# C decayed before the product, carried part accumulated in PSUM on the diagonal part (Mamba-2 block and MLP, one core)

## The diff under test

Before, ACT writes exp(A_cumsum) into e2, each head's in its own 64 partitions; VectorE multiplies e2 by S times C out of PSUM; POOL (VectorE for a group's last tile) adds that to yt. After, ACT writes exp(A_cumsum) of each head on all 128 partitions into a tile per head, POOL multiplies both by C, and PE accumulates S times decayed C on the diagonal part in pd, with 24 products of 64 rows in place of 12 of 128. VectorE reads pd once, after that. POOL's order in a tile changes too.

```diff
@@ PE: diag, off
                         mm = e.matmul(pd[h * HD:(h + 1) * HD, c, :], xs[:, c, h * HD:(h + 1) * HD], L[:, h, c, :],
-                                      start=True, stop=True)
+                                      start=(c % CPB == 0), stop=False)
...
                 e.wait_ge(rec, done(5 * (n + 1)))
+                e.wait_ge(cts_ok, done(n + 1))
                 for b in range(BATCH):
                     for c in range(NST):
-                        t = (b * CPB + c + 1) * P
-                        mm = e.matmul(pw_st[:, b, c, :], S[:, b, c, :], CT[:, t:t + P], start=True, stop=True)
+                        t = b * CPB + c + 1
+                        for h in range(HPT):
+                            mm = e.matmul(pd[h * HD:(h + 1) * HD, t, :], S[:, b, c, h * HD:(h + 1) * HD], CTs[h][:, t, :],
+                                          start=False, stop=(c == NST - 1))
@@ PE: wait_turn
-                    e.wait_ge(e2_off, done(n0 + k))
+                    e.wait_ge(rec, done(5 * (n0 + k)))
@@ ACT
-            def decay_start(n):
-                e.wait_ge(e2_free, done(n))
+            def decay_start(n, q=None):
+                e.wait_ge(pe_off, done(n))
+                if q is not None:
+                    e.wait_ge(pe_out, done(q))
+                    e.wait_ge(ysum_ok, done(q))
                 for h in range(HPT):
-                    d = slice(h * HD, (h + 1) * HD)
-                    a = e.activation(e2[d, :, :].rearrange("p (b c) n -> p b (c n)", b=BATCH)[:, :, P:LEN],
-                                     Ab[d, h, :].rearrange("p (b t) -> p b t", b=BATCH)[:, :, P:LEN], ACT.Exp)
+                    a = e.activation(CTs[h][:, :, :].rearrange("p (b c) n -> p b (c n)", b=BATCH)[:, :, P:LEN],
+                                     Ab[:, h, :].rearrange("p (b t) -> p b t", b=BATCH)[:, :, P:LEN], ACT.Exp)
@@ DVE
-                e.wait_ge(pe_diag, done(n + 1))
+                e.wait_ge(pe_off, done(n + 1))
                 e.wait_ge(y_ok, done(n))
                 e.scalar_tensor_tensor(yt[:, :], xT[:, :], D_sb[:, ds(n, 1)], pd[:, :, :].rearrange("p c n -> p (c n)"),
                                        ALU.mult, ALU.add).then_inc(y_diag, 1)
...
-            def y_carried(n):
-                e.wait_ge(pe_off, done(n + 1))
-                e.wait_ge(e2_ok, done(n + 1))
-                ev = e2[:, :, :].rearrange("p (b c) n -> p b c n", b=BATCH)[:, :, 1:CPB, :]
-                e.tensor_tensor(ev.rearrange("p b c n -> p b (c n)"), ev.rearrange("p b c n -> p b (c n)"),
-                                pw_st.rearrange("p b c n -> p b (c n)"), ALU.mult).then_inc(e2_off, 1)
...
                     recur(n)
+                    silu_z(n + 1, j)
                     y_direct(n)
-                    silu_z(n + 1, j)
                     silu_x(m, n + 1)
-                    y_carried(n)
@@ DVE: gate_last
-                e.tensor_tensor(yv, yv, ev, ALU.add).then_inc(y_add, 1)
@@ POOL
-            def summed(n):
...
-                e.tensor_tensor(yk, yk, ev, ALU.add).then_inc(y_add, 1)
...
+            def c_decayed(n, g):
+                e.wait_ge(e2_ok, done(n + 1))
+                e.wait_ge(c_ok, done(g + 1))
+                for h in range(HPT):
+                    ev = CTs[h][:, :, :].rearrange("p (b c) n -> p b (c n)", b=BATCH)[:, :, P:LEN]
+                    i = e.tensor_tensor(ev, ev, CT[:, :].rearrange("p (b t) -> p b t", b=BATCH)[:, :, P:LEN], ALU.mult)
+                i.then_inc(cts_ok, 1)
...
                 low_z(m0 + 2)
                 x_decayed(e, n0)
-
-                def tile(j, decayed=True):
+                c_decayed(n0, g)
+                low_x(m0 + 3)
+
+                def tile(j, end=False):
                     m, n = m0 + 1 + j, n0 + j
-                    low_x(m + 1)
                     exponents(n)
                     low_z(m + 1)
                     low_o(n - 1, j - 1)
-                    summed(n - 1)
-                    if decayed:
+                    if not end:
                         x_decayed(e, n)
+                    c_decayed(n, g)
+                    if not end:
+                        low_x(m + 2)
                     gated(n - 1, j - 1)
```

More of the change, by code:

```diff
@@ L118, in build @@
         y = sb("y", [P, TPG, TOK], stack=mix)
+        carry = ExitStack()
+        sb("y_hi_0", [P, TPG, P], F32R, stack=carry)
+        CTs1 = sb("CTs1", [P, CH, P], stack=carry)
+        carry.close()
         y_hi = sb("y_hi", [P, 2, TPG, P], F32R, stack=mix)
@@ L156, in build @@
         pw = ctx.enter_context(nc.psum_tensor("pw", [P, CH, P], F32))
+        CTs = (e2, CTs1)
         pw_st = pw[:, 0:BATCH * NST, :].rearrange("p (b c) n -> p b c n", b=BATCH)
@@ L229, in build @@
         y_diag = sem("y_diag_written")
-        e2_off = sem("carried_part_ready")
         ylo_ok = sem("y_lo_ready")
@@ L243, in build @@
         wexp_ok = sem("state_decay_exponent_ready")
-        y_add = sem("y_summed")
         y_ok = sem("y_gated")
-        e2_free = sem("e2_free")
+        cts_ok = sem("C_decayed_ready")
         rstd_ok = sem("rstd_ready")
@@ L573, in group @@
                 e.wait_ge(ms_ok, done(g * CH))
-                e.wait_ge(e2_off, done(n0))
+                e.wait_ge(rec, done(5 * n0))
                 e.wait_ge(dt_cp, done(4))
@@ L624, in group @@
                 e.wait_ge(wo_lo_ok, done(n + 1))
-                e.wait_ge(e2_off, done(n + 1))
                 e.wait_ge(y_diag, done(n + 1))
@@ L748, in tanh_c @@
                 e.wait_ge(tapsc, done(3 * (g + 1)))
-                e.wait_ge(pe_off, done(g * TPG))
+                e.wait_ge(cts_ok, done(g * TPG))
+                e.wait_ge(pe_g, done(g))
                 e.activation(CT[:, :], u[:, :], ACT.Tanh).then_inc(th_c, 1)
@@ L913, in group @@
                     tanh_x(m + 1, (g + 1) * CH - 1)
-                    decay_start(n)
+                    decay_start(n, (g + 1) * CH)
             with e.Fori(0, GROUPS - 1) as g:
@@ L970, in _ @@
             for s in (h_lo_ok, wdt_lo_ok, par_ok, sp, dt_cp, taps, tapsc, x_ok, c_ok, z_ok, btok_ok, g_ok, xs_ok, rec,
-                      gl_ok, y_diag, e2_off, ylo_ok, ylo_early, m_blo, m_flo, ysum_ok, ms_ok, acc_ok, ln_st, ln_mv, ln_ve, ln_ok, m_xlo, m_m1, m_m3,
+                      gl_ok, y_diag, ylo_ok, ylo_early, m_blo, m_flo, ysum_ok, ms_ok, acc_ok, ln_st, ln_mv, ln_ve, ln_ok, m_xlo, m_m1, m_m3,
                       m_m2, m_si, m_g, m_glo, m_r):
@@ L1058, in y_direct @@
                                        ALU.mult, ALU.add).then_inc(y_diag, 1)
-            def y_carried(n):
-                e.wait_ge(pe_off, done(n + 1))
-                e.wait_ge(e2_ok, done(n + 1))
-                ev = e2[:, :, :].rearrange("p (b c) n -> p b c n", b=BATCH)[:, :, 1:CPB, :]
-                e.tensor_tensor(ev.rearrange("p b c n -> p b (c n)"), ev.rearrange("p b c n -> p b (c n)"),
-                                pw_st.rearrange("p b c n -> p b (c n)"), ALU.mult).then_inc(e2_off, 1)
-            def gate_last(n):
-                yv = yt[:, :].rearrange("p (b t) -> p b t", b=BATCH)[:, :, P:LEN]
-                ev = e2[:, :, :].rearrange("p (b c) n -> p b (c n)", b=BATCH)[:, :, P:LEN]
-                e.wait_ge(e2_off, done(n + 1))
-                e.tensor_tensor(yv, yv, ev, ALU.add).then_inc(y_add, 1)
-                e.wait_ge(y_add, done(n + 1))
+            def gate_last(n):
+                e.wait_ge(y_diag, done(n + 1))
                 e.tensor_tensor(y[:, TPG - 1, :], y[:, TPG - 1, :], yt[:, :], ALU.mult).then_inc(y_ok, 1)
@@ L1244, in group @@
                     silu_x(m, n + 1)
-                y_carried(n)
                 gate_last(n)
                 if not last:
+                    e.wait_ge(x_ok, done(m + 1))
                     prepare_early(g)
@@ L1273, in group @@
                         norm1(c - 1)
-                if not last:
-                    e.wait_ge(ysum_ok, done((g + 1) * CH))
-                    e.sem_inc(e2_free, 1)
                 if last:
@@ L1360, in _ @@
         def _(e):
-            for s in (c_half, wx_lo_ok, wz_lo_ok, wo_lo_ok, xsd_ok, acol_ok, wexp_ok, y_add, y_ok, e2_free, rstd_ok, ln_r, m_lo1,
+            for s in (c_half, wx_lo_ok, wz_lo_ok, wo_lo_ok, xsd_ok, acol_ok, wexp_ok, y_ok, cts_ok, rstd_ok, ln_r, m_lo1,
                       m_lo3, m_lo2, m_z):
@@ L1390, in exponents, with gated @@
                                 ALU.subtract).then_inc(wexp_ok, 1)
-            def summed(n):
-                e.wait_ge(y_diag, done(n + 1))
-                e.wait_ge(e2_off, done(n + 1))
-                yk = yt[:, :].rearrange("p (b t) -> p b t", b=BATCH)[:, :, P:LEN]
-                ev = e2[:, :, :].rearrange("p (b c) n -> p b (c n)", b=BATCH)[:, :, P:LEN]
-                e.tensor_tensor(yk, yk, ev, ALU.add).then_inc(y_add, 1)
[L1399 to L1403, removed]
+            def c_decayed(n, g):
[5 more added lines that the diff above has]
+                i.then_inc(cts_ok, 1)
+            def gated(n, k):
```

(3 more changed lines are left out.)

## What the kernel has to compute

```python
zxbcdt = hidden_states @ in_proj_w.T            # gate, xBC, dt
xBC = silu(conv(xBC)); x, B, C = split(xBC)     # causal, 4 taps
Gm = einsum("bcihn,bcjhn->bhcij", C, B)
Y_diag = einsum("bhcij,bcjhd->bcihd", Gm * L, xs)          # L = exp(segment_sum(A dt))
states = einsum("bckhn,bhck,bckhd->bchdn", B, decay_states, xs)
# states are carried from chunk to chunk (new_states), then
state_decay = exp(A_cumsum)
Y_off = einsum("bckhn,bchdn,bhck->bckhd", C, states, state_decay)
y = (Y_diag + Y_off) + D_res
y = y * silu(gate); y = y * rsqrt(mean_of_group(y*y) + eps) * norm_w
x = layernorm(x + y @ out_proj_w.T)
# then a gated MLP with LoRA and a second layernorm
```

## The kernel as it stood

| | |
|---|---|
| median of 3 runs | 1820.05 us |
| the profiled execution | 1820.41 us, span 1818.6 us |
| TensorE, weight loads | 97% and 81% busy |
| VectorE, ScalarE, POOL | 77%, 62%, 40% busy |
| granted TensorE clock, mean | 0.991 |
| POOL gating pass, L1405, 128x1024 | 2392 ns, 55 times |
| VectorE carried product, L1064, 128x768 | 947 ns, 64 times |
| VectorE adding it at a group's end, L1072 | 958 ns, 8 times |
| PE idle before L490 and before L540 | 3.2 us and 13.3 us in all |

### Its profile

The page is one execution under the profiler, slowest core; times in us unless marked ns, Lnnn a source line. Parts: engine busy times, 40 slices in busy tenths (PEclk is TensorE's granted clock), DMA queues, the critical chain, the costliest instruction groups (busy, mean ns, idle before and its releaser), DMA issues.

```text
span 1818.6 us, 32926 instructions
## 1 busy us (share of the span) xinstructions
PE 1763.6 (97%) x10359; PEld 1480.6 (81%) x10359; DVE 1392.7 (77%) x1503; ACT 1127.5 (62%) x2125; POOL 721.1 (40%) x696
## 2 busy tenths in 40 slices
PE   6999999999999999999999999999999999799998
PEld 5788788888888888878887888888887887678877
DVE  7788868886888778886888688877888688874444
ACT  3788638873788368854887388827885488332221
POOL 1356225541555136512662156414661356323310
PEclk8999999999999999999999999999999999899999
DMA  4233113220232022301331133202330233102201
GB/s 161 97 117 103 42 37 118 103 76 25 90 121 98 6 83 107 121 17 52 110 115 58 35 98 105 97 6 96 112 104 22 71 100 107 45 16 81 78 19 41
DMA packets 58054, 140.42 MB, mean 77 GB/s; under 512 B 7120, under 2 KB 18672, under 8 KB 49840
## 3 DMA queue, kind: packets, MB, share of 16 engines
q1 hardware_dynamic: 58032, 140.13, 23.1%
HBM read 137.49 MB, written 2.62 MB: 77 GB/s over the span
## 4 chain that ended last, share of the span: by engine, by line
PE 75%; issue 11%; DVE 8%; POOL 4%; ACT 1%; SPq 0%; DMA 0%; DVEq 0%; POOLq 0%; ACTq 0%
PE pz L433 7%; PE pz L435 7%; PE pz L434 7%; PE px L433 7%; PE px L435 7%; PE px L434 7%; PE pd L510 6%; PE pw L520 4%; PE pw L499 4%; PE pd L533 4%; PE pd L535 4%; PE pd L534 4%; PE pw L490 3%; DVE ysum L1093 2%; DVE u L982 1%
## 5 line engine op out<-in xcount | busy, mean ns | idle before, releaser
L765 ACT ACTIVATE L<-Ab,a_col 128x128 f32<-128x128 f32 x1024 | 306.9, 388 | 13.4 <-POOL a_col L1385 5.8
L982 DVE SCALAR_TENSOR_TENSOR u<-px,convx,u 128x1022 f32<-128x1022 f32 (+2 forms) x216 | 276.1, 1278 | 26.0 <-DVE u L982 10.0
L433 PE MATMUL pz<-hT_hi,wz_hi 128*128 128x512 f32 (+1 forms) x664 | 272.6, 410 | 0.9 <-DVE u L982 0.9
L433 PE MATMUL px<-hT_hi,wx_hi 128*128 128x512 f32 (+1 forms) x664 | 268.0, 404 | 0.4 <-DVE u L982 0.4
L435 PE MATMUL px<-hT_hi,wx_lo 128*128 128x512 f32 (+1 forms) x664 | 261.5, 394 | 0.0
L435 PE MATMUL pz<-hT_hi,wz_lo 128*128 128x512 f32 (+1 forms) x664 | 260.9, 393 | 0.0
L434 PE MATMUL pz<-hT_lo,wz_hi 128*128 128x512 f32 (+1 forms) x664 | 259.7, 391 | 0.0
L434 PE MATMUL px<-hT_lo,wx_hi 128*128 128x512 f32 (+1 forms) x664 | 259.5, 391 | 0.0
L1018 DVE TENSOR_TENSOR L<-L,G 128x1024 f32<-128x1024 f32 x128 | 168.5, 1355 | 89.8 <-ACT L L777 89.8
L533 PE MATMUL pd<-wo_hi,y_hi 128*128 128x512 f32 x512 | 205.0, 400 | 4.1 <-DVE y_lo L1081 4.1
L294 POOL TENSOR_TENSOR xsd<-xs,w_st 128x384 f32<-128x384 f32 x126 | 102.2, 832 | 252.8 <-DVE xs L1024 252.8
(11 more groups left out here) (166 smaller groups left out, 3649.5 us busy)
## 6 DMA issues: line engine op xcount, KB each, us to landing
Ab<-acum_scr SPq DMA_DIRECT2D x64, 1024.0 KB, 4.6
wx_raw<-in_wpair SPq DMA_DIRECT2D x73, 256.0 KB, 3.0
wz_raw<-in_wpair SPq DMA_DIRECT2D x73, 256.0 KB, 3.1
wo_raw<-in_wo SPq DMA_DIRECT2D x64, 256.0 KB, 2.6
wx_raw<-in_w1T SPq DMA_DIRECT2D x10, 256.0 KB, 2.9
wz_raw<-in_w3T SPq DMA_DIRECT2D x10, 256.0 KB, 2.9
wo_raw<-in_w2T SPq DMA_DIRECT2D x10, 256.0 KB, 2.9
y<-in_hT SPq DMA_DIRECT2D x4, 512.0 KB, 5.9
```

The lines of the kernel that those rows point to most:

```text
L433: e.matmul(ps[0:rows, b, :], w_hi[:, k, 0:rows], hT_hi[:, k, t], start=(k == 0), stop=False)
L765: a = e.activation(L[:, h, c, :], Ab[:, h, c * P:(c + 1) * P], ACT.Relu, bias=a_col[:, c, h:h + 1], scale=-1.0)
L982: e.scalar_tensor_tensor(u3[:, :, back:LEN], ps[:, :, 0:LEN - back], w(TAPS - 1 - back), u3[:, :, back:LEN], ALU.mult, ALU.add).then_inc(s ...
```

## On the chip

New time over old: 1.0635, so slower.

The changed kernel took 1936.97 us (median of 4 runs, 1936.22 to 1937.92), the kernel before 1821.15 us beside it: a ratio of 1.0635, with an interval of 1.0619 to 1.0651. It is slower by 116 us. The forecast was 1916 us, and the time lies 1 us above its range.

The account below looks back on a forecast made before the run. PE sets the tile's 16.68 us before; the change makes a loop through POOL, ACT and VectorE 18.96 us. Sum: 1820 + 100 + 6 - 8 = 1918 us; forecast 1916 us, with 1880 to 1936 holding it 8 times in 10.

Parts of the forecast that it names:

- The main cause: Tile loop through POOL, ACT and VectorE: two POOL passes between xsd and a_col lengthen it from 15.24 to 18.96 us.
- The size of the main term: Tile loop: six of a group's seven steps lose 13.7 us, less about 1 us; about 100 us for eight groups.
- what a group's end gives back: Group's end: VectorE saves 1.9 us, waits longer for pd's sum; at most PE's 13.3 us wait returns, 8 taken.
- The term for PE: PE's carried product: 24 matmuls of 64 rows take 1.4 us against 1.3; 64 tiles lose about 6 us.
- The strongest way to the other side: Tile loop: ACT's other work hides POOL's passes; PE gains 16 us, loses 6: 1810 us; faster by over 0.2%: 0.06.

## Review

### Why the prediction was right in its direction and its main mechanism, and wrong at a group's end

**The main cause, forecast and shown: two POOL passes inside a loop that was nearly as long as PE's tile.** The prediction held that the path from the weighted x (xsd) over POOL's gating, the copy a_col, the decay matrix L, L times G and xs back to the next xsd needed 15.24 of the tile's 16.68 us, and that two passes of 1.86 us would make it 18.96 us. Measured: 18.82 us a step. With the small a_col copy moved ahead of the passes and all work kept, the kernel took 1848.1 us in place of 1937.0; with the passes left out, 1806.7; and the kernel before with nothing but two such passes of 1.47 us put at that place took 1916.1 against 1819.9.

**A second loop that the prediction did not have.** With one pass alone the kernel took 1851.4 us: the first pass costs 45 us and the second 86. By the loop over a_col the step would have been 16.98 us; it was 17.36, and xs waited for PE. VectorE's product S<-S,dec, which decays the carried states, ended only 0.29 us behind POOL's gating and took 1.43 us in place of 0.42. PE's product of the carried states waits for it, PE's transposes come behind that product, and xs and xsd behind the transposes. PE's weight loads waited 45.4 us in all for the carried states, as much as the pass cost; this is read from the trace, no run took that wait away alone. The second pass then makes the loop over a_col the longest, and the step goes from 17.36 to 18.82 us. So with one pass the cost comes by a way that the prediction did not name, and with two the step is set by the loop that it did name.

**The size of the main term.** It was put at 13.7 us a group, from six steps of 2.28 us. The six steps cost 2.14 us each. The prediction held POOL's sum over yt, which the change takes out, to lie outside the loop; in the trace of before it ran beside L times G, and without it the two products took 2.36 us in place of 2.67. Gating went from 2.39 to 2.55 us. With a first step 0.3 us shorter, a group's seven steps cost 12.5 us, 99 us for all groups.

**The step that failed: what a group's end gives back.** The prediction took off 1 us a group for the time that xsd had stood ready before PE, and 8 us in all because VectorE's list is shorter there and PE waits there; together 16 us in favour. The first part came: from the last xsd to PE's use of it went 1.67 us in place of 2.59. The second came the other way round. The stretch from a group's last xsd to the next group's first did not shrink, it grew by 2.0 to 2.8 us, 17 us over the seven stretches; so with the 0.9 us that came, the rest of a group's end cost 2.9 to 3.6 us each time, 23 us in all, where 8 us had been taken off. Two waits of PE are read from the trace. PE waits 1.35 us for the carried states, as S<-S,dec now runs beside POOL and takes about 1.5 us in place of 0.42. And behind the later gating ScalarE's y_hi and VectorE's y_lo come later, and PE waits 1.70 us for the second squares in place of 0.64. In four of the seven stretches 0.75 us more comes with a fall of TensorE's clock. Without the passes the stretch was 76.9 us in place of 77.8, so VectorE's shorter list gives something back only there. In the kernel before with two passes added it was 80.2 to 81.0 us, so the passes lengthen it, not PE's new order. No run took one of the two waits away alone.

**The term for PE.** The 24 products of 64 rows were put at 0.1 us a tile above the 12 of 128, and 6 us were added. Without the passes the step was 16.64 us against 16.68 before: the term is nothing. Even had it been real, it could not have been added to a tile that the loop sets. Put together: 110 us forecast for the loop where 99 came, 6 for PE where none came, and 16 taken off where 17 were to be added. The sum was 1918 us and the forecast 1916, with no reason given for the 2 us. That it came within 21 us of the measured time is in part luck: the first two terms were too large by 17 us and the third was off by 33 us the other way.

**The strongest way to the other side,** that ScalarE's other work hides the passes, did not come: in the tile read, ScalarE waited 2.52 us for a_col, and 123 us in all. The 1810 us named for it is near the 1806.7 us that the kernel takes with the passes left out: without them the rest of the change is worth 12.5 us.

**What remains with a_col moved.** That kernel is still 29 us slower than before and 41 us slower than the one without passes. Its trace shows S<-S,dec at 1055 ns and 0.3 us more a step, and PE's weight loads wait 24.4 us in all for the carried states, where they wait 0.5 without the passes: that would be 24 of the 41 us. It is argued from the trace, not shown by a run.

### What to carry to other kernels

When an engine off the critical path gets more work, its busy share (POOL had 40%) says nothing: follow the loop from one of its results round to the same result of the next tile, add up the lengths and compare with the period; what goes beyond it costs its full excess in every tile. Look for a second loop as well: a short product of VectorE that has to wait for POOL and that PE waits for closed one here, and with one pass PE's wait in it was as long as the whole cost, 45 us. In the order of such an engine, put the small results that others wait for ahead of long passes: a copy of 0.2 us moved ahead of its neighbours was worth 89 us. And a term that fits another engine's path is not added on top of the loop that sets the tile.

### What the runs showed of the hardware

In these traces a product of VectorE with both operands in SBUF does not share with POOL, it waits: S<-S,dec, 0.42 us alone, took 1.49 us in the changed kernel, 1.00 with a_col moved and 1.43 with one pass, and ended each time 0.28 to 0.29 us after POOL's running instruction (530.57 against 530.29, 489.27 against 488.99, 508.67 against 508.38), while the product and the sums that read PSUM kept 0.41 to 0.42 us. The Trainium skill says so in "GPSIMD Engine Reference", section 1, Specifications (POOL's SBUF interfaces are shared with VectorE, with contention for instructions in a 2-port mode or with two SBUF inputs), and in "SBUF — State Buffer", section "SBUF: two separate sides" (an exclusive lock for the whole instruction, the other fully blocks). The traces agree.

A product or a sum of 128x768 costs POOL about twice what it costs VectorE: 1.84 us for a pass over C and 1.86 us for the sum over yt, against 0.96 us for the same sum on VectorE and 0.95 us for its carried product. A POOL product that read one tile twice took 1.47 us. "GPSIMD Engine Reference" of the Trainium skill, section 4.1, Engine selection, puts POOL at about twice slower for operations with two inputs; these rows agree.

PE's matmuls with 64 weight columns in the two halves of the output's partitions start within 0.01 us of each other, so two cost what one of 128 does (pairs 0.11 us apart).

The clock fell four times between the first xsd and the last in the changed kernel, each time about 1 us after PE's wait for the second squares: from 641.7 to 645.1 us the granted clock was 0.51, the lower of its two levels (1.2 and 2.4 GHz), and PE's products of 128x512 took 0.63 us in place of 0.39. The 13 us behind that wait then have a mean of 0.87. They have 0.87 in all four of the stretches between groups that take 80.5 to 80.6 us and 1.00 in all three of 79.8. The kernel before with two passes shows the same: 0.87 in its three stretches of 80.9 to 81.0 us and 1.00 in the four of 80.2 to 80.3. So such a fall costs about 0.75 us, and the four together 3 of the 116 us. What decides where it comes is not shown: PE was busy 6.1 to 6.2 of the 8 us before in all seven stretches. In the kernel before the clock stayed at 1.00 over the same part of the run. The table by windows of the changed kernel gives a long and a short stretch (busy us and counts of PE, weight loads, VectorE, ScalarE, POOL; then clock, DMA share, GB/s):

```profile
641.00:654.00 13.00, 13.00 (x54) 10.60 (x54) 10.87 (x12) 3.93 (x5) 1.10 (x2) 0.87 0.00 0
431.00:444.00 13.00, 12.29 (x56) 10.23 (x57) 10.87 (x11) 5.53 (x6) 1.10 (x2) 1.00 0.00 0
```
